# The banks of a scatter opened by its first products, and the first turn of the loop written out

**Trace summary.** The page is one execution under the profiler, slowest core; times in us unless marked ns, Lnnn a source line. Parts: engine busy times, 40 slices in busy tenths (PEclk is TensorE's granted clock), DMA queues, the critical chain, the costliest instruction groups (busy, mean ns, idle before and its releaser), DMA issues.

```text
span 471.1 us, 7748 instructions
## 1 busy us (share of the span) xinstructions
PE 400.4 (85%) x2220; PEld 214.9 (46%) x2220; DVE 382.7 (81%) x875; ACT 233.9 (50%) x441; POOL 56.2 (12%) x105
## 2 busy tenths in 40 slices
PE   3606999999888999999999999999988049999995
PEld 2503456776453543333333333333436015567764
DVE  6598967789889888988999899987545889767883
ACT  3400443342532167777777777778873005343322
POOL 2720002212000210000000000000004600021210
PEclk9999999999897579999999999999997559999999
DMA  6200011223077811111111111100200000112103
GB/s 169 59 0 1 0 35 38 65 67 89 28 276 233 324 36 46 53 52 51 47 51 53 52 44 52 45 1 3 68 1 0 0 1 1 35 33 67 44 24 90
DMA packets 25768, 27.49 MB, mean 58 GB/s; under 512 B 3920, under 2 KB 17488, under 8 KB 25680
## 3 DMA queue, kind: packets, MB, share of 16 engines
q1 hardware_dynamic: 25744, 27.20, 18.7%
HBM read 17.08 MB, written 9.98 MB: 57 GB/s over the span
## 4 chain that ended last, share of the span: by engine, by line
PE 79%; DVE 13%; ACT 4%; issue 2%; DMA 1%; DVEq 0%; ACTq 0%
PE ps L1211 14%; PE ps L1221 13%; PE ps L1196 7%; PE ps L1040 6%; PE ps L1078 6%; PE ps L1061 3%; PE ps L1063 3%; PE ps L1062 3%; DVE heads_out L739 3%; PE ps L1093 3%; PE ps L1094 3%; DVE values L736 3%; ACT probs L630 2%; PE ps L1003 2%; DVE neg_max L849 2%
## 5 line engine op out<-in xcount | busy, mean ns | idle before, releaser
L849 DVE TENSOR_REDUCE neg_max<-ps 128x1 f32<-128x512 f32 x256 | 160.8, 680 | 14.0 <-PE ps L1196 13.9
L630 ACT ACTIVATE probs<-ps 128x512 f32<-128x512 f32 x256 | 137.2, 602 | 42.4 <-PE ps L1211 41.2
L1196 PE MATMUL ps<-stacks 63*128 63x512 f32 x256 | 106.3, 498 | 1.5 <-DVE neg_max L849 1.1
L1211 PE MATMUL ps<-stacks 64*128 64x512 f32 x256 | 94.9, 461 | 4.7 <-ACT probs L630 4.6
L1211 PEld LDWEIGHTS ps<-stacks 64*128 64x128 f32 x256 | 41.1, 188 | 75.8 <-ACT probs L630 65.1
L1221 PE MATMUL ps<-probs,v_ext 128*32 128x512 f32 x512 | 69.0, 612 | 0.0
L1196 PEld LDWEIGHTS ps<-stacks 63*128 63x128 f32 x256 | 43.9, 196 | 18.2 <-DVE neg_max L849 13.9
L540 ACT CAST stacks<-ps 128x512 fp32r<-128x512 f32 x32 | 17.2, 590 | 66.9 <-PE ps L1040 66.9
L779 DVE TENSOR_TENSOR probs<-slot_row,slot 128x512 f16<-128x512 f16 x64 | 39.2, 686 | 0.1
L459 POOL TENSOR_TENSOR w_lo<-w_gu,w_hi 128x512 fp32r<-128x512 f32 x16 | 20.3, 1276 | 143.1 <-ACT w_hi L525 143.1
L804 DVE TENSOR_TENSOR vae_and_gates<-heads_out,ps 128x512 f32<-128x512 f32 x32 | 21.7, 687 | 16.9 <-ACT heads_out L548 9.0
(11 more groups left out here) (157 smaller groups left out, 531.8 us busy)
## 6 DMA issues: line engine op xcount, KB each, us to landing
stacks<-parts_dram SPq DMA_DIRECT2D x64, 128.0 KB, 2.4
parts_dram<-part_hi SPq DMA_DIRECT2D x8, 512.0 KB, 3.5
parts_dram<-part_lo SPq DMA_DIRECT2D x8, 512.0 KB, 5.2
w_gu<-in_L_ffn_Wg_dram SPq DMA_DIRECT2D x16, 128.0 KB, 2.1
w_gu<-in_L_ffn_Wu_dram SPq DMA_DIRECT2D x16, 128.0 KB, 2.2
wd_sb<-in_L_ffn_Wd_dram SPq DMA_DIRECT2D x16, 128.0 KB, 2.2
x<-in_L_attn_x_dram SPq DMA_DIRECT2D x4, 256.0 KB, 3.5
stacks<-k_rows_dram SPq DMA_DIRECT2D x2, 512.0 KB, 6.8
```

The costliest lines, as they stand in the source:

```text
L630: nc.scalar.activation(probs[:, u // HG, u % HG, :], ps[:, RING + ring_bank(step, u), :], ACT.Exp, scale=SCORE_SCALE).then_inc(probs_ready, 1)
L849: nc.vector.tensor_reduce(neg_max[:, g, col, qt:qt + 1], ps[:, ring_bank(step, u), :], AX.X, ALU.max, negate=True).then_inc(max_taken, 1)
L1196: nc.tensor.matmul(ps[:, ring_bank(step, u), :], q_stack[rows, g, pp, chunk(qt)], k_stack[rows, g, pp, :], start=True, stop=True).then_inc ...
L1211: nc.tensor.matmul(ps[:, RING + ring_bank(step, u), :], k_stack[rows, g, pp, chunk(c)], q_stack[rows, g, pp, :], start=True, stop=True).th ...
```

**Starting point.**

| what | before |
|---|---|
| median time of three runs | 474.01 us (473.26 to 474.25) |
| the profiled execution: its time, its span | 472.87 us, 471.1 us |
| PE (TensorE) busy | 400.4 us (85% of the span) |
| DVE (VectorE) busy | 382.7 us (81%) |
| ACT (ScalarE) busy | 233.9 us (50%) |
| POOL (GpSimd) busy | 56.2 us (12%) |
| the chain that ended last | PE 79%, DVE 13%, ACT 4%, issue 2%, DMA 1% |

**Computes.**

```python
def _L0_ffn_ref(x, gate_w, Wg, Wu, Wd):
    logits = jnp.einsum('bsd,de->bse', x, gate_w)
    affinity = jax.nn.softmax(logits, axis=-1)
    gating, index = jax.lax.top_k(jnp.transpose(affinity, (0, 2, 1)), K)
    x_sel = x[b_idx, index]
    g = jnp.einsum('bekd,edi->beki', x_sel, Wg)
    u = jnp.einsum('bekd,edi->beki', x_sel, Wu)
    h = jax.nn.silu(g) * u
    out = jnp.einsum('beki,eid->bekd', h, Wd)
    contrib = out * gating[..., None]
    return jnp.zeros_like(x).at[b_idx, index].add(contrib)

x = x + 0.5 * _L0_ffn_ref(_layernorm(x), L0_ffn_gate_w, L0_ffn_Wg, L0_ffn_Wu, L0_ffn_Wd)
x = x + _L0_attn_ref(_layernorm(x), ...)
x = x + 0.5 * _L0_ffn_ref(_layernorm(x), L0_ffn_gate_w, L0_ffn_Wg, L0_ffn_Wu, L0_ffn_Wd)
```

**Modification.** The four products of zeros go. `scatter` gets a flag `first`; with it, the high product of each batch starts its bank anew instead of adding to it. The flag is fixed when the program is built, so the first turn of the loop, which holds the scatter of expert 0, is written out ahead of it, and the loop of TensorE does the turns 1 and 2. The other engines' programs are not touched.

```diff
-                def scatter(i, o, final, batches=range(B)):
+                def scatter(i, o, final, batches=range(B), first=False):
...
                     for b in batches:
-                        nc.tensor.matmul(ps[:, b, :], wy_hi[:, u, b, :], place[:, u, b, :], start=False, stop=False, skip_group_check=True)
+                        nc.tensor.matmul(ps[:, b, :], wy_hi[:, u, b, :], place[:, u, b, :], start=first, stop=False, skip_group_check=True)
                         last = nc.tensor.matmul(ps[:, b, :], wy_lo[:, u, b, :], place[:, u, b, :], start=False, stop=final, skip_group_check=True)
...
                 pe.wait_ge(slot_facts_ready[l], 4)
                 pe.wait_ge(picked_ready[l], 4 * B)
-                for b in range(B):
-                    nc.tensor.matmul(ps[:, b, :], zeros[:, 0:P], zeros[:], start=True, stop=True)
                 turn_down(0, 0)
-                with pe.Fori(0, E // 2 - 1) as i:
+                for o in (1, 2):
+                    down(0, o)
+                    gate_up(0, o + 1)
+                    turn_down(0, o)
+                    scatter(0, o - 1, False, first=o == 1)
+                with pe.Fori(1, E // 2 - 1) as i:
                     for o in (1, 2):
                         down(i, o)
                         gate_up(i, o + 1)
```

**Predicted.** TensorE, busy 14.00 of 14.00 us in the expert loop, sets the pace. Each layer gives back 1.02 - (0.66 - 0.44) = 0.80 us, both 1.6 us, from 474.0 us: 472.4 us predicted, range 471.3 to 473.9 us.

**Outcome.** Run time stayed within half a per cent, down by 0.26%.

The changed kernel took 471.88 us (median of 20 runs, 470.99 to 473.67), the kernel before 473.18 us (median of 20, 472.47 to 474.45). The ratio is 0.9974, with a 95% interval of 0.9964 to 0.9984: faster by 0.26%, or 1.2 us, with an interval of 0.8 to 1.7 us. Forecast were 1.6 us less, a time of 472.4 us, in a range of 471.3 to 473.9 us. The forecast started from 474.01 us, the median of three runs; over twenty runs the kernel before has 473.18 us.

A forecast was written before the change was run, and what follows sets the result against it.

The forecast's parts named there:

- The sum of 1.6 us: Both MoE layers: each gives back 1.02 us of zeros less (0.66 - 0.44) us for exposed turns, 0.80 us.
- the turns of expert 0's output: Four turns after ScalarE's last copy: 0.44 us behind the zeros, 0.66 us when starting on an idle TensorE.
- GpSimd's low weights would be ready in time: Expert 2's low weights, ready at 72.86 us, precede TensorE's first load for them, moved to 72.93 us, by 0.07 us.
- The written-out turn is neutral: In TensorE's expert loop, the written-out turn replaces one pass with the same work; later turns just move ahead.
- The rival of the forecast: TensorE's sequencer pauses 1.3 us per layer for the written-out turn's fresh code, giving 475.0 us; slower by over 0.2%: chance 0.10.
- the scatter opens the banks itself adds no instruction: In the MoE layers' scatter, opening each bank in the first scattered product adds no instruction.
- the attention follow at the same distance: Between the two MoE layers, the attention follows at the same distance as before.

**Why the prediction was right, and which of its terms were off.**

**The cause.** The kernel became faster because four products of zeros in each MoE layer stood on TensorE's chain, right behind a wait for ScalarE, with TensorE full for the rest of the layer. From the end of ScalarE's last copy to the first down product it was 1.60 us with them and 0.74 us without: 0.86 us in each layer. With the zeros alone left out and the loop whole (so that nothing cleared the banks) the kernel took 471.38 us, beside 472.96 us for the kernel before; with the zeros doubled it took 474.66 us. Both lie 1.6 to 1.7 us from the kernel before, on either side of it. With four products of zeros put back into the changed kernel but issued ahead of the wait it took 471.13 us, so what they cost depended on their place.

**The sum of 1.6 us.** It was 1.02 us of zeros less 0.22 us that the turns of expert 0's output would take longer at the head of the stretch, so 0.80 us a layer. The traces show 0.86 us, or 1.72 us for both. The term that was a little off is the turns: 0.63 us in the changed kernel, not the 0.66 us taken from another place; and they follow the copy by 0.11 us, where the zeros had followed it by 0.13 us. The 0.86 us is also what four more products of zeros cost in the kernel with the zeros doubled (0.87 us): what starts behind the wait pays for the start, whether zeros or turns, and each product of zeros in the stream is worth 0.22 us and not a quarter of 1.02 us. The rest of the first layer moved ahead by the whole amount: 48.31 us from the first down product to the finished scatter before, 48.28 us after. The Trainium skill, in TensorE: Matmul & The Clock Gate, section "Step-by-step: what each phase is for", puts the gap of back-to-back products of 512 columns at 216 ns at the fast clock. These runs agree, with (1.89 - 1.02) / 4 = 0.218 us for each added product of zeros.

**GpSimd's low weights would be ready in time.** They were forecast 0.07 us ahead of TensorE's first weight load for them. This step missed, by little: the load did wait for them. In the changed kernel the weights were ready at 71.88 + 1.27 = 73.15 us, and the load at 73.20 us lists 0.30 us of idle time ended by GpSimd, where the kernel before lists 0.24 us of plain issue. From the copy's end the load moved ahead by only 73.73 - 71.01 - (73.20 - 71.28) = 0.80 us, but it is hidden under the down products, and the product behind it still ends at 73.20 + 0.76 = 73.96 us, 2.68 us behind the copy, where it was 73.76 + 0.79 - 71.01 = 3.54 us. The wait costs nothing, but there is hardly any slack left: a further gain at this place would meet it. One such gain is in sight: the turns must stay behind the copy, which empties bank 7, but the down product behind them writes bank 6 and could be issued ahead of the wait, where TensorE is idle for 0.83 us. No run tried it.

**The written-out turn is neutral.** The rival of the forecast was a pause of TensorE for fresh code, put at 1.3 us in each layer; no run or trace shows such a pause. With the turn written out and the zeros kept the kernel took 472.97 us beside 472.96 us, with a ratio of 0.9999, and the layer took 48.30 us in its trace. What the longer program shows in the profile is one more load of 16 KB of instructions, in all three kernels with the written-out turn. The page of the kernel before, and then that of the changed one:

```profile
q8 instruction: 12, 0.20, 0.2%
q8 instruction: 13, 0.21, 0.2%
```

That the scatter opens the banks itself adds no instruction: the changed kernel has eight products less and none more, and the layer behind them is as long as before. The Trainium skill says in PSUM — Partial Sum Buffer, section "The four PSUM rules", that a product with the flag of a group's first one overwrites what the bank holds. A trace doesn't show what a bank holds; what it shows is that the eight products that cleared the banks are gone.

**Why 1.2 us was measured and not 1.7.** In the first comparison the medians were 471.88 and 473.18 us; its interval, 0.8 to 1.7 us, ends just short of the 1.72 us of the traces. The two later kernels without zeros behind the wait gained 1.6 and 1.8 us, and the second of them has the written-out turn, and the scatter that opens the banks itself, too. The shortest executions say the same: 472.47 us before and 470.99 us changed in the first comparison, and in the later set 472.67 us before, 471.03 us with the zeros left out and 471.08 us with the zeros in the wait, so gains of 1.5 to 1.6 us. What varies lies outside of the expert loops, for the most part between the MoE layers, in code that none of these kernels changes. The forecast had the attention follow at the same distance; single executions don't keep it. From the finished scatter of layer one to the last copy of gathered tokens of layer two, the profiled ones took 294.47 us (before), 295.97 us (changed), 294.19 us (turn written out, zeros kept), 294.53 us (zeros out, loop kept), 294.25 us (zeros twice) and 295.23 us (zeros in the wait). So one execution can hold a difference as large as the gain. The profiled execution of the changed kernel lost its whole gain so: 1.50 us there, and 0.27 us ahead of the first layer's landmark. Of the 1.50 us, 1.15 us are one transfer step. SyncE's part of the timeline there, first of the kernel before and then of the changed kernel:

```profile
131.63 1.16 SPq L334 DMA_DIRECT2D parts_dram<-part_lo  x2
135.91 1.78 SPq L341 DMA_DIRECT2D stacks<-parts_dram  x4
```

```profile
131.20 1.16 SPq L334 DMA_DIRECT2D parts_dram<-part_lo  x2
136.63 1.78 SPq L341 DMA_DIRECT2D stacks<-parts_dram  x4
```

The loads of `stacks` wait for the stores of `part_lo` to land: 4.28 us from the first of these stores to the first load before, 5.43 us here, and 4.27 or 4.28 us in the other four traces. The transfer rate from 118 to 152 us, in slices of 0.85 us, shows the late end; again first before, then changed:

```profile
GB/s 0 0 0 0 0 0 0 0 0 0 0 0 159 388 70 373 243 332 378 383 140 0 174 277 330 405 390 388 383 393 284 253 292 256 212 270 292 268 92 7
GB/s 0 0 0 0 0 0 0 0 0 0 0 0 207 386 205 388 202 361 371 333 27 7 0 195 282 311 395 407 405 400 383 277 294 246 364 212 284 313 164 12
```

Before, the stores end within the slice that starts at 135.00 us. In the changed kernel a thin rest of 27 GB/s, about what one of the 16 DMA engines moves when all together move 400, goes on to 136.1 us. And in this trace alone an instruction load of 16 KB falls among these stores, in the stretch from 131 to 136 us; in the other five it lies well ahead of them or behind them. That the load held up the one engine that it shared is thus the likely cause of the 1.15 us, but no experiment was made on it. Nor is it settled whether this is chance or comes with the change, whose written-out turn adds a load and moves the later ones: the changed kernel's shortest executions are as short as those of the other kernels without zeros behind the wait, which speaks against a loss in every one.

The clock adds to the spread. From the finished scatter to the first store of `part_lo` it is 10.19 and 10.20 us in the two traces in which the first projections of the attention ran at a granted clock of 1.00 (turn written out; zeros twice), 10.71 to 10.90 us in the three in which they ran partly at 0.50, and 11.22 us in the one (zeros in the wait) in which they ran at 0.54 falling to 0.50. The three kernels without zeros behind the wait have the three longest of these stretches. With one trace of each that can be chance, and the medians leave little room for it: the gains of 1.6 and 1.8 us are close to the 1.72 us won in the layers.

**What to carry to other kernels.**

A cheap instruction's price depends on which side of a wait it stands: ahead of it, in the idle time, four products were free; behind it, on an engine that stays full to the end of the stage, they cost their full 0.87 us. Clear an accumulator with the first product that writes it, or do the clearing while waiting for something else. Where the gain sought is as small as the spread of a stage that wasn't touched, measure it from a landmark just ahead of the change to one just behind it, and confirm it by doubling the suspected cost.

**What the runs showed of the hardware.**

In the unchanged stretch between the layers, TensorE's granted clock falls to 0.50, the lower of its two levels (1.2 GHz of 2.4), after TensorE, full within the MoE layer, was busy for only 2.45 of the 4.00 us from 120 to 124 us (kernel before). It doesn't fall at the same work in each execution: the kernel before is at 0.50 from 127 to 129 us and back at 1.00 from 130 us, the changed one at 0.50 from 125 to 127 us, and the one with the turn written out and the zeros kept is at 1.00 up to 130 us and at 0.50 from 131 us, though it too was busy for 2.46 us from 120 to 124 us. The first projections of the attention show it. In the timeline of the run with the turn written out and the zeros kept, and then of the run with the zeros in the wait:

```profile
125.78 1.12 PE L1168 MATMUL ps<-xnT,wi_sb 128*128 128x512 f32 x2 [0.68 <-ACT xnT L509]
126.75 1.02 PE L1168 MATMUL ps<-xnT,wo_sb 128*128 128x512 f32 x2
```

```profile
124.89 2.08 PE L1169 MATMUL ps<-xnT,wi_sb 128*128 128x512 f32 x2 [0.68 <-ACT xnT L509]
126.76 1.91 PE L1169 MATMUL ps<-xnT,wo_sb 128*128 128x512 f32 x2
```

The same products take 1.12 + 1.02 us at a granted clock of 1.00 and 2.08 + 1.91 us at one of 0.54 falling to 0.50. Within the expert loops, from 72 to 113 and from 417 to 458 us, the granted clock was 1.00 in the kernel before and in the changed one, with and without the zeros, so they were not needed to keep it up.

The profile counts the loads of instructions on the same 16 DMA engines as the kernel's data. In the one trace in which such a load of 16 KB fell among stores on which loads wait, a rest of the stores ended some 1.1 us behind the others, at the rate of one engine.
